# Scratch rows of queries and keys laid out in the order of the score products

## The diff under test

The scratch tensor gets the order of the contraction rows: for each head pair, each of its two heads, each of the 16 rows of a head, the three terms stand beside each other. Five stores a half write them (the high part of keys and queries goes to two terms, the low part to one), and three fetches a half read them: two of 48 partitions for the keys, one of 96 for the queries. The row order in `q_t` and `k_t` changes alike in both. The counts of the semaphores follow.

```diff
--- before.py
+++ after.py
@@ -48,7 +48,8 @@
 PV_LAG = 6
 SCALE = HEAD ** -0.5
 W2_SCALE = HIDDEN ** -0.5
-QK_ROWS = 3 * 2 * HEAD
+HEAD_ROWS = 3 * HEAD
+QK_ROWS = 2 * HEAD_ROWS
 MAX_ROWS = 2 * HEADS
 
 KEY_COL = [0, 512, 1024, 896]
@@ -221,7 +222,7 @@
         rstd = {n: sb("rstd_" + n, [P, TILES]) for n in ("x", "y", "h", "z")}
         shift = {n: sb("shift_" + n, [P, TILES]) for n in ("x", "y", "h", "z")}
 
-        scratch = nc.dram_tensor("qk_scratch", [2, 2 * DIM, TOKENS], F32, kind="Internal").ap()
+        scratch = nc.dram_tensor("qk_scratch", [2, PAIRS, 2, HEAD, 3, TOKENS], F32, kind="Internal").ap()
         q_words, k_words = q_t[:, :, :].bitcast(F32), k_t[:, :, :].bitcast(F32)
 
         ps = ctx.enter_context(nc.psum_tensor("ps", [P, 8, 512], F32))
@@ -269,28 +270,34 @@
                     return slice(half * TOKENS // 2, (half + 1) * TOKENS // 2)
 
                 def send(half):
-                    for s, done in ((0, "qk_h"), (1, "qk_l")):
-                        sp.wait_ge(S[done], b * TILES + (half + 1) * TILES // 2)
-                        sp.dma_start(scratch[s, :, halves(half)].rearrange("(c p) t -> p c t", p=P),
-                                     qk_s[:, s, :, halves(half)].bitcast(F32))\
-                          .then_inc(S["scratch_in" if half == 0 else "scratch_in_late"], 16)
+                    done = S["scratch_in" if half == 0 else "scratch_in_late"]
+                    c = halves(half)
+                    rows = scratch.rearrange("s (c a) e p j t -> (a e p) (s c) j t", c=CH)
+
+                    def store_rows(part, blocks, term):
+                        sp.dma_start(rows[:, blocks, term, c], qk_s[:, part, blocks, c].bitcast(F32)).then_inc(done, 16)
+
+                    sp.wait_ge(S["qk_h"], b * TILES + (half + 1) * TILES // 2)
+                    store_rows(0, slice(0, 2 * CH), 0)
+                    store_rows(0, slice(CH, 2 * CH), 2)
+                    store_rows(0, slice(0, CH), 1)
+                    sp.wait_ge(S["qk_l"], b * TILES + (half + 1) * TILES // 2)
+                    store_rows(1, slice(CH, 2 * CH), 1)
+                    store_rows(1, slice(0, CH), 2)
 
                 def fetch_k(half):
                     c = halves(half)
-                    sp.wait_ge(S["scratch_in" if half == 0 else "scratch_in_late"], b * 32 + 32)
-                    for j, ks in enumerate((0, 1, 0)):
-                        kp = scratch[ks, DIM:2 * DIM, c].rearrange("(a e p) t -> e p a t", e=2, p=HEAD)
-                        for e in range(2):
-                            dst = k_words[32 * j + HEAD * e:32 * j + HEAD * e + HEAD, :, c]
-                            sp.dma_start(dst.rearrange("p (a e) t -> p e a t", e=2)[:, e, :, :], kp[e])\
-                              .then_inc(S["qk_in" if half == 0 else "qk_in_late"], 16)
+                    sp.wait_ge(S["scratch_in" if half == 0 else "scratch_in_late"], (b + 1) * 80)
+                    for e in range(2):
+                        dst = k_words[HEAD_ROWS * e:HEAD_ROWS * e + HEAD_ROWS, :, c]
+                        sp.dma_start(dst.rearrange("p (a e) t -> p e a t", e=2)[:, e, :, :],
+                                     scratch[1, :, e, :, :, c].rearrange("a p j t -> (p j) a t"))\
+                          .then_inc(S["qk_in" if half == 0 else "qk_in_late"], 16)
 
                 def fetch_q(half):
                     c = halves(half)
-                    for j, qs in enumerate((0, 0, 1)):
-                        sp.dma_start(q_words[32 * j:32 * j + 32, :, c],
-                                     scratch[qs, 0:DIM, c].rearrange("(a p) t -> p a t", p=32))\
-                          .then_inc(S["qk_in" if half == 0 else "qk_in_late"], 16)
+                    sp.dma_start(q_words[0:QK_ROWS, :, c], scratch[0, :, :, :, :, c].rearrange("a e p j t -> (e p j) a t"))\
+                      .then_inc(S["qk_in" if half == 0 else "qk_in_late"], 16)
 
                 send(0)
                 fetch_k(0)
@@ -388,10 +395,10 @@
                 kind, qt, heads = UNITS[n]
                 before = [i for i in range(n) if banks[i] == banks[n]]
                 if n == 0:
-                    pe.wait_ge(S["qk_in"], (b + 1) * 144)
+                    pe.wait_ge(S["qk_in"], (b + 1) * 48)
                     pe.wait_ge(S["qk_l"], b * TILES + TILES)
                 if kind == "scores" and qt == TILES // 2 and heads[0] == 0:
-                    pe.wait_ge(S["qk_in_late"], (b + 1) * 144)
+                    pe.wait_ge(S["qk_in_late"], (b + 1) * 48)
                 if before:
                     if UNITS[before[-1]][0] == "turn":
                         pe.wait_ge(S["rows_in"], 2 * (b * TILES + UNITS[before[-1]][1] + 1))
```

## What the kernel has to compute

```python
x = x + _layernorm(attention(_layernorm(x)))   # 16 heads of 16, rope on q and k, causal softmax
x = x + _layernorm(ffn(_layernorm(x)))         # silu(x @ W1.T) * (x @ W3.T), Walsh-Hadamard, @ W2.T

# in attention, for each head
attn = jnp.einsum('bhqd,bhkd->bhqk', q, k) * scale
attn = jax.nn.softmax(jnp.where(causal, -jnp.inf, attn), axis=-1)
out = jnp.einsum('bhqk,bhkd->bhqd', attn, v)
```

## Where the time went without the edit

| | before |
|---|---|
| time, median of 3 runs | 502.63 us (501.79 to 503.1) |
| the profiled execution | 503.94 us, its span 502.2 us |
| granted TensorE clock, mean | 0.92 |
| PE, DVE, ACT, POOL busy | 415.0, 281.3, 210.2, 161.4 us |
| DMA packets, bytes | 31751, 32.76 MB |
| HBM read, written | 21.76 MB, 10.49 MB |
| time of the hardware queue's packets, share of 16 engines | 28.5% |

### One profiled run, no edit

How to read it: one execution, slowest core, us unless ns; L and a number is a source line. 1 busy time by engine, 2 the same in 40 slices (tenths; PEclk the granted TensorE clock), 3 DMA queues, 4 the chain that set the end, 5 groups by cost and what they waited for, 6 DMA issues and landing times.

```text
span 502.2 us, 7871 instructions
## 1 busy us (share of the span) xinstructions
PE 415.0 (83%) x2880; PEld 343.4 (68%) x2880; DVE 281.3 (56%) x936; ACT 210.2 (42%) x302; POOL 161.4 (32%) x280
## 2 busy tenths in 40 slices
PE   0669587998689998988599988988699889858993
PEld 0559554657579976557499965566699775448992
DVE  7454688036847679246856686257566781173114
ACT  4435222872433317843422338723333249422222
POOL 3136000642512215624412227514222226321332
PEclk9999965799979999999789999999599999996996
DMA  7639900000298001100697002001982002000001
GB/s 216 222 110 185 205 5 1 1 3 0 84 208 153 20 1 40 44 1 1 139 193 133 1 1 84 1 1 42 169 162 49 2 0 85 1 1 1 1 0 43
DMA packets 31751, 32.76 MB, mean 65 GB/s; under 512 B 2400, under 2 KB 30816, under 8 KB 31712
## 3 DMA queue, kind: packets, MB, share of 16 engines
q1 hardware_dynamic: 31712, 32.25, 28.5%
HBM read 21.76 MB, written 10.49 MB: 64 GB/s over the span
## 4 chain that ended last, share of the span: by engine, by line
PE 61%; DVE 14%; issue 8%; ACT 7%; DMA 6%; SPq 2%; POOL 1%; DVEq 0%; ACTq 0%; POOLq 0%
PE ps L250 33%; PE ps L423 8%; PE ps L437 7%; PE ps L411 6%; ACT probs L623 5%; DVE masked_scores L879 3%; DMA qk_scratch<-qk_s 2%; DMA raw_bias<-in_b_out 2%; DMA q_t<-qk_scratch 2%; PE ps L465 1%; DVE qk_s L840 1%; DVE xy L941 1%; PE ps L383 1%; DVE stats_h L826 1%; SPq L285 1%
## 5 line engine op out<-in xcount | busy, mean ns | idle before, releaser
L879 DVE CUSTOM_DVE_ANT_0 masked_scores<-ps,mask_row 128x128 bf16<-128x128 f32 (+3 forms) x256 | 114.1, 488 | 46.2 <-PE ps L411 45.7
L250 PE MATMUL ps<-xt,w_s 128*128 128x256 f32 x768 | 112.9, 297 | 0.0
L250 PEld LDWEIGHTS ps<-xt,w_s 128*128 128x128 f32 x768 | 107.7, 205 | 0.5
L762 POOL TENSOR_TENSOR hid_s<-gate,hid_s 128x512 fp32r<-128x512 f32 x32 | 41.1, 1285 | 137.5 <-ACT hid_s L635 137.5
L411 PE MATMUL ps<-k_t,q_t 96*128 96x128 f32 (+3 forms) x256 | 74.7, 368 | 10.8 <-DMA q_t<-qk_scratch 5.3
L623 ACT ACTIVATE probs<-ps 128x1280 f32<-128x1280 f32 x64 | 76.6, 1246 | 12.1 <-PE ps L423 10.8
L423 PEld LDWEIGHTS ps<-q_t,k_t 128*128 128x128 f32 x256 | 45.5, 202 | 34.0 <-ACT probs L623 17.4
L423 PE MATMUL ps<-q_t,k_t 128*128 128x512 f32 (+3 forms) x256 | 57.8, 353 | 6.9 <-ACT probs L623 5.3
L411 PEld LDWEIGHTS ps<-k_t,q_t 96*128 96x128 f32 x256 | 44.2, 200 | 24.6 <-DVE maxima L879 17.1
L250 PE MATMUL ps<-w_s,hid_s 128*128 128x256 f32 x384 | 57.4, 287 | 2.5 <-POOL hid_s L762 2.5
L250 PEld LDWEIGHTS ps<-w_s,hid_s 128*128 128x128 f32 x384 | 52.7, 193 | 3.7 <-POOL hid_s L762 2.9
(11 more groups left out here) (99 smaller groups left out, 481.5 us busy)
## 6 DMA issues: line engine op xcount, KB each, us to landing
qk_scratch<-qk_s SPq DMA_DIRECT2D x16, 512.0 KB, 5.7
k_t<-qk_scratch SPq DMA_DIRECT2D x48, 128.0 KB, 4.4
q_t<-qk_scratch SPq DMA_DIRECT2D x24, 256.0 KB, 7.2
xa<-in_x SPq DMA_DIRECT2D x4, 512.0 KB, 9.0
xy<-in_x SPq DMA_DIRECT2D x4, 512.0 KB, 3.5
out<-xy SPq DMA_DIRECT2D x8, 256.0 KB, 2.2
o_t<-in_w SPq DMA_DIRECT2D x1, 1024.0 KB, 10.8
raw_w<-in_w SPq DMA_DIRECT2D x1, 1024.0 KB, 8.3
```

The lines of the kernel that those rows point to most:

```text
L250: ins = eng.matmul(o, lhs(i), rhs(j), start=first and n == 0, stop=last and n == 2, skip_group_check=skip)
L762: pool.tensor_tensor(hid_s[:, a % 2, 1, :], gate[:, a % 2, :], hid_s[:, a % 2, 0, :].bitcast(F32), ALU.subtract).then_inc(S["hid_l"], 1)
L879: ins = dve.tensor_tensor_reduce(masked_scores[:, SCORE_NO[n] % 2, i * keys:(i + 1) * keys], ps[:, banks[n], i * keys:(i + 1) * keys], mas ...
```

## Timing with the edit

Change in run time: -0.39%.

The changed kernel takes 500.57 us (median of 20 runs, 498.25 to 503.08) against 502.68 us for the kernel before (20 runs, 500.6 to 504.73): ratio 0.9961, 95% interval 0.9945 to 0.9977. That is 2.1 us, 0.4%, faster.

A forecast was written before the change was run, and what follows sets the result against it. Transfers, not the queue, were taken to bind the first batch's packing. About 0 for its early half, about +1.5 us for its late half and 0 to 1 us for later batches led to 504.3 us, range 500.0 to 509.5.

The forecast's parts named there:

- the price of the added stores: Query and key packing: 0.5 MB more stored per half, at 211 GB/s, costs an estimated 2.4 us per half.
- The fetches' gain: First batch's packing: early half's fetches take 2 to 3 us less; late half gains 1.5 us from fewer issues ahead.
- The case that the forecast named against itself: Wide key fetches take 4 us off each half; first batch's packing ends 4 us earlier, 499 us; faster by over 0.3%: 0.22.
- Its reason for the late half: First batch, late half: fewer issues, about 0.45 us each, ahead of the late fetches save 1.5 us.
- transfers bind the first batch: First batch's packing: transfers, not the queue, set the bound; DMA share 0.91 to 1.08 from 35 to 61 us.
- a loss of 0 to 1 us: Later batches: landings sit near the edge, any delay beyond it is paid three more times; 0 to 1 us in all.
- its 10.9 us in three waits: Idle time before score products put down to the fetches: 10.9 us in three waits, two in the first batch.

## Review

### Why the prediction was wrong

The forecast was 504.3 us, slower, with a range from 500.0 to 509.5; measured are 500.57 us, faster by 2.1 us. The time lies inside the range, at its low end, and the direction was missed.

**Main cause.** The wide fetches give back a little more than the added stores cost. Fetching keys over 48 partitions in place of 16 raises their rate from 127–128 to 219 GB/s. With the new layout and its stores kept but the fetches cut again to 16 and 32 partitions, the kernel took 510.36 us, against 501.22 us for the changed kernel and 501.6 us for the one before on the same chip. So the stores cost about 8.8 us and the wide fetches return about 9.1 us. That large offset is shown. The small net is less sure: 2.1 us in the first comparison, 0.4 us in the second.

**The step that failed: the price of the added stores.** A batch is packed in two halves, an early and a late one, each with its stores and then its fetches. The forecast priced the extra 0.5 MB a half at 211 GB/s, the mixed rate of a stretch with stores and fetches: 2.4 us, and this twice in the first batch. The first half's stores run at 328 GB/s; from the first issue to the last landing they took 6.0 us in place of 4.5, 1.5 us more. In the second half they landed 4.2 us behind the query fetch ahead of them, in place of 2.6: 1.6 us more. So 4.8 us were forecast and 3.1 us measured.

**The fetches' gain, about right.** The forecast was 2 to 3 us for the early half and 1.5 us for the late one. From landed stores to landed queries the early half took 9.4 us (35.79 to 45.2) in place of 11.8 (34.91 to 46.7), 2.4 us less; the late half took 10.30 in place of 11.45, 1.15 us less. With the measured stores the sum of the first batch is 1.5 + 1.6 - 2.4 - 1.15 = -0.5 us, where the forecast had about +1.5 (its own terms, 4.8 - 2 - 1.5, give +1.3). A second trace of each kernel gives stores of 1.5 and 1.5 us more and fetches of 2.1 and 1.6 us less, -0.7 us. The case that the forecast named against itself, 4 us off each half and 499 us, had the direction but nearly twice the gain: both halves together saved 3.6 us.

**Its reason for the late half, wrong.** That term was put down to fewer issues ahead of the last fetch. With nine wide fetches a half, six issues more than in the changed kernel, the time from landed stores to landed queries was 9.21 us in place of 10.30, and the kernel took 498.6 us against 501.22 on the same chip. The number of issues costs nothing while the transfers are full; the width counts.

**Where the change acts.** The forecast said that transfers bind the first batch. They do: by two traces each, the late score product of that batch, the one that waits for the second half's fetches, comes 30.38 and 31.33 us behind the first store before, 29.94 and 30.61 us after, 0.6 us sooner in the mean. For the later batches it allowed a loss of 0 to 1 us, as their landings sit near the edge. The reading behind this was off: of its 10.9 us in three waits, 5.3 and 5.5 us are one wait of the first batch, counted for the products and for their weight loads, and only 0.2 us are a wait of a later batch. But the edge is there. With fetches over 16 and 32 partitions in batches 1 to 3 alone the kernel took 507.7 us against 501.85 for the kernel before, and the products waited 6.0 us in those batches, in place of 0 to 0.3. In the changed kernel the wide fetches only make up for the stores: the early half's queries land 16.2 us behind the first store before and 15.9 us after (means of three batches and two traces), and in none of the four traces do the products wait more than 0.32 us in these batches. So the transfers can have brought them at most some 0.3 us each.

**What stays open: the size of the net gain.** The profiled spans are 502.2 and 502.0 us before, 499.3 and 499.3 after, 2.8 us apart. Of this 0.6 us is the late product of the first batch. Another 1.2 us is that the first score product of batches 1 to 3 comes sooner: summed over the three, 49.57 and 49.55 us behind the first stores before, 48.47 and 48.17 us after. What stands ahead of it are 36 products of which TensorE is busy throughout, and their length goes with the granted clock. Batch 3, before and then after, on the timeline and in the busy view of the same stretch:

```profile
359.15 6.80 PE L250 MATMUL ps<-xt,w_s 128*128 128x256 f32 x36
359.15:365.79 6.64, 6.64 (x39) 6.64 (x37) 1.44 (x3) 1.33 (x3) 0.00 (x0) 0.61 1.12 226
...
358.19 5.50 PE L251 MATMUL ps<-xt,w_s 128*128 128x256 f32 x36
358.19:363.67 5.48, 5.48 (x39) 5.29 (x37) 1.54 (x3) 1.35 (x4) 0.00 (x0) 0.80 1.10 269
```

A second trace of the kernel before had its low grants in other batches (0.61, 0.78 and 0.66 in batches 1 to 3, in place of 0.76, 0.67 and 0.61). The last 1.0 us is in the last stage, which has no scratch transfers: from the last attention to the end 90.3 and 90.4 us before, 89.4 and 89.2 after. Its steps keep their times up to 48 products, which took 8.15 us at a granted clock of 0.70 before and 7.28 us at 0.80 after:

```profile
454.97:463.12 8.15, 8.14 (x50) 7.94 (x48) 1.54 (x3) 1.95 (x4) 0.78 (x1) 0.70 0.01 2
...
452.99:460.27 7.28, 7.28 (x50) 7.08 (x48) 1.54 (x3) 1.96 (x4) 0.77 (x1) 0.80 0.01 2
```

But kernels with the new layout and other fetches show 89.1 to 90.4 us for this stage, so it does not follow the change as such. Nothing tried here tells why the clock was granted so, nor whether the change moves it. The direction of the whole, then, rests in part on something that the forecast had no term for; what it had wrong by its own terms is the 1.7 us of the stores.

### What to carry to other kernels

Price a transfer by the rate of its own shape, read from a stretch in which nothing else moves (here 328 GB/s for stores over 128 partitions), and not by the mean of a stretch that mixes stores with fetches (211). Where a DMA share of 1.1 stands beside half the usual GB/s, look at how many partitions the transfer spans. It can pay to store rows twice if this turns 16-partition fetches into 48-partition ones, here 4.2 MB more written for a fetch rate of 219 in place of 128 GB/s, though the net was only 0.4 to 2.1 us. A wait that reads as nothing in a steady stage may still sit at the edge: slower fetches cost 5.9 us there at once, while faster ones could gain little, as TensorE's own work came last. And before a gain of a few tenths of a per cent is put down to a change, look stage by stage at the granted clock of the same work.

### What the runs showed of the hardware that was not expected

- Cutting one 96-partition fetch of 768 KB into three of 192 to 288 KB raised its rate from 245 to 289 GB/s; with the key fetches cut likewise the kernel went from 501.22 to 498.6 us. The Trainium skill, "DMA: Bandwidth & Descriptors", section "Rules for kernel authors", advises to coalesce small transfers into one large one; at these sizes the runs here show the reverse, and the measurement decides.
- A DMA engine counts as fully busy at 127 GB/s as well as at 289 (shares 1.15 and 1.04): the share says that packets are under way, not at what rate.
- The clock granted to 48 products of the last stage, the same work in all kernels, was 0.70 and 0.73 in two traces of the kernel before and 0.80 and 0.82 in two of the changed one, and they took 8.15 and 7.83 against 7.28 and 7.10 us. With the new layout and nine wide fetches it was 0.72 again (7.91 us).
